# The last attention of an eight-block kernel: projections and output projection as two 64-column tiles, and a new order of the projections

**Profiler page.** The page is one execution under the profiler, slowest core; times in us unless marked ns, Lnnn a source line. Parts: engine busy times, 40 slices in busy tenths (PEclk is TensorE's granted clock), DMA queues, the critical chain, the costliest instruction groups (busy, mean ns, idle before and its releaser), DMA issues.

```text
span 4612.5 us, 80073 instructions
## 1 busy us (share of the span) xinstructions
PE 3994.3 (87%) x27039; PEld 2404.0 (52%) x27039; DVE 3159.4 (68%) x9004; ACT 2066.1 (45%) x4817; POOL 1524.9 (33%) x1291
## 2 busy tenths in 40 slices
PE   6898989899898996998868889898988989859995
PEld 3444445444454544875534444444444444439995
DVE  6777777778777773557746586767777686765555
ACT  1353645354454552322225455555555555534442
POOL 0010101010010103342015565646565555644553
PEclk7898999899999998999989999999999999979998
DMA  5122222122122107861128411212111121145666
GB/s 120 22 32 45 29 39 38 31 37 44 33 34 39 21 11 229 255 186 53 46 89 96 72 58 40 64 33 60 48 54 47 46 60 45 46 151 103 112 106 167
DMA packets 320349, 327.56 MB, mean 71 GB/s; under 512 B 161062, under 2 KB 253630, under 8 KB 318814
## 3 DMA queue, kind: packets, MB, share of 16 engines
q1 hardware_dynamic: 275898, 250.27, 21.4%
q0 software_dynamic: 39936, 70.87, 9.2%
q10 hardware_dynamic: 4112, 1.29, 0.2%
HBM read 182.56 MB, written 92.94 MB: 60 GB/s over the span
## 4 chain that ended last, share of the span: by engine, by line
PE 65%; DVE 23%; ACT 4%; issue 3%; DMA 2%; POOL 2%; SPq 2%; ACTq 0%; DVEq 0%; POOLq 0%
PE PS L2290 6%; PE PS L2810 6%; PE PS L2341 5%; PE PS L2305 4%; PE PS L850 4%; PE PS L2354 4%; DVE a_mm L1246 3%; PE PS L2821 3%; PE PS L817 3%; PE PS L790 3%; DVE PS L2621 2%; PE PS L2325 2%; PE PS L828 2%; PE PS L1754 2%; PE PS L636 2%
## 5 line engine op out<-in xcount | busy, mean ns | idle before, releaser
L1246 DVE TENSOR_REDUCE a_mm<-PS 128x4 f32<-128x512 f32 (+3 forms) x960 | 605.4, 650 | 283.2 <-PE PS L794 249.8
L2695 POOL TENSOR_TENSOR d_ef<-d_ef,d_soft 128x768 f32<-128x768 f32 (+3 forms) x512 | 639.8, 1259 | 363.4 <-DVE d_soft L2630 360.9
L999 ACT ACTIVATE a_PT<-PS 128x512 f32<-128x512 f32 x896 | 513.0, 601 | 496.6 <-PE PS L828 335.8
L2402 ACT ACTIVATE d_ef<-PS,d_soft 128x128 f32<-128x128 f32 (+3 forms) x1024 | 531.1, 525 | 407.5 <-DVE d_soft L2630 350.4
L2621 DVE CUSTOM_DVE_ANT_0 PS<-PS,d_cmask 128x128 f32<-128x128 f32 (+3 forms) x1024 | 481.8, 512 | 271.8 <-PE PS L2325 228.4
L2305 PE MATMUL PS<-W 64*128 64x128 f32 (+3 forms) x2048 | 421.4, 489 | 89.9 <-ACT d_ef L2402 71.7
L2413 ACT ACTIVATE d_tf<-PS 128x512 f32<-128x512 f32 (+1 forms) x384 | 201.8, 526 | 297.5 <-PE PS L2325 296.7
L2325 PEld LDWEIGHTS PS<-ident,d_ef 64*128 64x128 f32 x5120 | 220.7, 143 | 219.2 <-issue 86.9
L1453 POOL DMA_INDIRECT list<-a_tok,slots x64 | 63.4, 991 | 813.1 <-ACT a_PT L999 784.7
L2341 PE MATMUL PS<-d_tf,W 128*64 128x512 f32 x1280 | 324.1, 638 | 6.3 <-DVE d_tf L2639 6.2
L2325 PE MATMUL PS<-ident,d_ef 64*128 64x64 f32 x5120 | 237.1, 229 | 102.5 <-ACT d_tf L2413 37.1
(11 more groups left out here) (389 smaller groups left out, 7980.9 us busy)
## 6 DMA issues: line engine op xcount, KB each, us to landing
W<-W SPq DMA_DIRECT2D x768, 64.0 KB, 2.0
W<-in_exp SPq DMA_DIRECT2D x96, 384.0 KB, 4.7
e_xg<-xrow SPq DMA_DIRECT2D x144, 132.5 KB, 2.1
a_Q<-scr SPq DMA_DIRECT2D x384, 32.0 KB
yrow<-bc_ob SPq DMA_DIRECT2D x48, 256.0 KB, 5.3
W<-in_exp SPq DMA_DIRECT2D x16, 768.0 KB, 10.1
scr<-a_qsp SPq DMA_DIRECT2D x24, 384.0 KB, 3.0
acc<-in_zero POOLq DMA_DIRECT2D x34, 256.0 KB, 12.1
```

The lines of the kernel that those rows point to most:

```text
L999: e.activation(PT[:, 4 * (n % 2) + q4, :], RS.of(("exp", n, q4))[:, :], ACT.Exp, scale=S0).then_inc(act.sem, act.mark(("exp", n, q4)))
L1246: e.tensor_reduce(mm[:, i % 2, kind, c:c + len(gs)], RP.of(("top", b, u, kind, gs[0]))[:, 0:len(gs) * n].rearrange("p (g k) -> p g k", g=l ...
L2402: e.activation(ef[:, n % 7, r, 0:nk], S.of(("exp", n))[:, r, 0:nk], ACT.Exp, scale=-1.0, bias=nm[:, n % 7, r:r + 1], accum_out=zz[:, n % 7 ...
L2695: e.tensor_tensor(ef[:, n % 7, :, 0:nk], ef[:, n % 7, :, 0:nk], zr[:, n % 7, :].unsqueeze(2).to_broadcast([128, 2, nk]), ALU.mult).then_in ...
```

**Timings so far.**

- three timed runs: 4611.97, 4616.9, 4617.42 us (median 4616.9)
- span of the profiled execution: 4612.5 us; its own whole time is not given apart from it
- TensorE matmul busy: 3994.3 us, 87%
- TensorE weight load: 2404.0 us, 52% (beside the matmuls)
- VectorE: 3159.4 us, 68%
- ScalarE: 2066.1 us, 45%
- GpSimd: 1524.9 us, 33%
- mean granted TensorE clock: 0.930 of 2.4 GHz
- projections, L2290 with W as weights: 294.5 us busy, 640 records
- output projection, L2354: 265.4 us busy, 1024 records
- chain that ended last: TensorE 65%, VectorE 23%, ScalarE 4%

**Task.**

```
h = rms(x, ln_w)                               # 8 batches, S = 512, D = 256
q = (h @ wq).reshape(B, S, 32, 64)             # 32 heads of 64
k = (h @ wk).reshape(B, S, 8, 64)              # 8 key heads, 4 query heads share one
v = (h @ wv).reshape(B, S, 8, 64)
q, k = _rope(q, k)
scores = einsum('bqhd,bkhd->bhqk', q, k) / 8;  causal mask
o = einsum('bhqk,bkhd->bqhd', softmax(scores), v).reshape(B, S, 2048)
x = x + o @ wo
...                                            # then the experts, on rms(x, ff_ln_w)
```

**Change tried.** Three edits, all in `phase_d`.

The list of projections. In the numbers of the steps of a batch: v's second half of the positions moves from step 48 of the batch before to step 1; q from 6 to 5; k's second half from 3 to 13; q from 22 to 21 and from 38 to 37; and for the next batch k from 44 to 45, q from 54 to 53, v's first half from 46 to 61. Those at 9, 25, 41, 57 stay. Each step number is now 4m + 1, so the step before it ends in an output projection.

Projections and output projection are issued as two matmuls on 64 columns of weights each, whose results go to the lower and the upper 64 partitions of the same bank. The records double: 16 a projection, 16 an output projection.

```diff
             projects = []
             for b in range(-1, 8):
+                n = 64 * b + 1
                 if b >= 0:
-                    projects.append((64 * b + 3, ("k", b, 1)))
-                    projects += [(64 * b + 16 * hp + 6 + 3 * hh, ("q", 4 * b + hp + 1, hh)) for hp in range(3)
+                    projects += [(n, ("v", b, 1)), (n + 12, ("k", b, 1))]
+                    projects += [(n + 16 * hp + 4 + 4 * hh, ("q", 4 * b + hp + 1, hh)) for hp in range(3)
                                  for hh in range(2)]
                 if b < 7:
-                    n = 64 * b if b >= 0 else -64
-                    projects += [(n + 44, ("k", b + 1, 0)), (n + 46 if b >= 0 else 1, ("v", b + 1, 0)),
-                                 (n + 48 if b >= 0 else 2, ("v", b + 1, 1)),
-                                 (n + 54, ("q", 4 * b + 4, 0)), (n + 57, ("q", 4 * b + 4, 1))]
+                    projects += [(n + 44, ("k", b + 1, 0)), (n + 52, ("q", 4 * b + 4, 0)), (n + 56, ("q", 4 * b + 4, 1)),
+                                 (n + 60 if b >= 0 else 1, ("v", b + 1, 0))]
...
                         for k in range(2):
-                            if kind == "v":
-                                j = 2 * c + s
-                                l, r = hT2[:, b % 2, k, 128 * j:128 * j + 128], wv[:, k, :]
-                            else:
-                                w, o = (wq, 512 * (a % 4) + 256 * c) if kind == "q" else (wk, 256 * c)
-                                l, r = w[:, k, o + 128 * s:o + 128 * s + 128], hT2[:, b % 2, k, :]
-                            e.matmul(p[:, :], l, r, start=(k == 0), stop=(k == 1)
-                                     ).then_inc(pe.sem, pe.mark((kind, a, c, s)))
+                            for x in range(2):
+                                if kind == "v":
+                                    o = 128 * (2 * c + s) + 64 * x
+                                    l, r = hT2[:, b % 2, k, o:o + 64], wv[:, k, :]
+                                else:
+                                    w, o = (wq, 512 * (a % 4) + 256 * c) if kind == "q" else (wk, 256 * c)
+                                    o += 128 * s + 64 * x
+                                    l, r = w[:, k, o:o + 64], hT2[:, b % 2, k, :]
+                                e.matmul(p[64 * x:64 * x + 64, :], l, r, start=(k == 0), stop=(k == 1)
+                                         ).then_inc(pe.sem, pe.mark((kind, a, c, s)))
...
                     for g in range(4):
-                        e.matmul(Y, oT[:, J % 2, 128 * g:128 * g + 128], wo[:, hp, g, :],
-                                 start=(g == 0), stop=(g == 3)).then_inc(pe.sem, pe.mark(("out", J)))
+                        for x in range(2):
+                            at = 128 * g + 64 * x
+                            e.matmul(Y[64 * x:64 * x + 64, :], oT[:, J % 2, at:at + 64], wo[:, hp, g, :],
+                                     start=(g == 0), stop=(g == 3)).then_inc(pe.sem, pe.mark(("out", J)))
```

**Predicted.** TensorE, busy 87% of the span, was taken as the bound, so its time and work moved into its idle could pay. Terms -21.5 - 21 - 3.5 - 12 + 6.4 + 6.3 = -45.3 us took 4616.9 to 4571.5, range 4530 to 4604.

**Effect.** Run time went down by 0.74%.

The changed kernel took 4583.8 us (median of 4 runs, 4580.2 to 4586.2), the kernel before 4615.6 beside it; the ratio is 0.9926 with a 95% interval of 0.9912 to 0.9940. Forecast were 4571.5, with a range of 4530 to 4604. It became faster, by 32 us where 45 were forecast.

What follows compares the result with a forecast made beforehand.

Steps and rivals of the forecast that it cites:

- Part 1: Last attention, TensorE's array shape: grouping 64-column projections with output projections saves shape changes; -21.5 us, bounds -25 and -15.
- isolated projection: Projection not behind a group of its shape: two shape changes, 3.77 us against 3.44 behind an output projection; 52 places.
- The entry: Entering the 64-column shape is cheaper than entering the full one, by 0.04 us at each of 128 output projections.
- the two changes: Step 24: routing counts at full array now stand between two more shape changes, costing 0.3 us in each of 8 batches.
- Part 2: k's second half, step 3 to 13: fills TensorE idle, 0.4 us growth, 3.0 gained in each of 7 batches; -21 us.
- The side effect on the clock: Scores 12 to HT: with idle filled, TensorE's clock should stay at 2.4 GHz; 0.5 us a batch, -3.5 us.
- Part 3: First batch: earlier q projections give GpSimd's DMA waits a step or more of lead; -12 us, bounds 0 and -25.
- Part 4: Lateness: VectorE rotation waits after steps 5, 21, 37, 53, +6.4 us; exponential waits around steps 45 to 48, +6.3 us.
- Moved, but not absorbed: Rival: waits for exponentials and of the first batch follow the moved work; 4602 us, chance 0.17.
- More is gained: Rival: GpSimd never blocked, first batch loses 25 us of waits, lateness costs nothing; -74 us, 4543, chance 0.17.
- The weights rival: Rival: weight loads of 64-column pairs come into view in projections and output projections; +78 us, 4650, chance 0.05.
- The long run: Rival: output projection plus projection, 5.3 us without scores, runs other engines dry; 0.89 us at 60 places, 4612, chance 0.08.

Runs made afterwards that it cites:

- e1: Changed kernel's 64-column tiles alone, with the old kernel's list of projection steps; ratio 1.0000 to the kernel before.
- e5: Changed kernel with the output projection back at full width, projections still two 64-column tiles; ratio 0.9943 to the kernel before.
- e3: Changed kernel with k's second half put back from step 13 to step 3; ratio 0.9990 to the kernel before.
- e10: Changed kernel with k's second half at step 3 and half of its DMAs left out from the second batch on; ratio 0.9959 to the kernel before.
- e6: Changed kernel without the second contraction half of k's projection at step 13; ratio 0.9899 to the kernel before.

**Why the prediction was right, and where its terms were off.**

**Part 1 (forecast -21.5).** Right in kind and nearly in size. An isolated projection cost 3.73 us (step 5: 4.51 before, 0.78 after) and one behind an output projection 3.43 (step 4: 3.63 to 7.01, which is 3.38, with the 0.05 that the output projection saved). The difference is 0.29 before rounding, not 0.33: the 0.05 I charged to the following scores did not show (step 6: 4.22 and 4.23). The entry is worth 0.05, not 0.04 (step 4 is 3.63 before and 3.58 in e1). The routing counts' step grew by 0.16 although its output projection saved 0.05, so the two changes cost 0.21, where I took 0.3. Together 52 x 0.29 + 8 x 0.2 + 128 x 0.05 - 8 x 0.21 = 21.4 us. That this is the forecast's figure is partly luck, since the errors of the terms cancel. The 0.20 a step in e5 supports the mechanism.

**Part 2 (forecast -21 and -3.5).** The size held, 3.0 us a batch between e3 and the changed kernel; the step "3.43 us of TensorE work, 0.4 of growth" did not. With k in them, steps 12 to 16 grow by 1.1 us (e10 19.0, changed 20.1), so 2.3 is absorbed. Another 2.2 us (e3 21.2, e10 19.0) is a gain that I left out of the sum: k's DMAs no longer stand before q's, and I named that relief without pricing it; some of the 2.2 may be the clock's. The side effect on the clock was wrong in sign. In my stretch it rose from 0.87 to 0.91. But behind HT it now falls in five of six batches, where it fell in one of six before, and steps 17 and 18 take 7.84 us on average where they took 6.28: +1.6 us a batch, not -0.5. The fourth batch, from which I read, was that one.

**Part 3 (forecast -12).** This failed. The wait of TensorE for GpSimd stayed (29.3 and 30.9 us), and so did GpSimd's, which I had expected to be shorter by a third or more. The first stretch lost 7.0 us, of which about 4.5 are what any batch lost; the rest is within the scatter of the first stretch. I read the wait as set by the distance between projections, but the landing of q's DMAs was set by the fills. The rows that would have told it, the DMA share per stretch of the first batch (1.00 from 2480 to 2520 us before), I did not weigh. My terms gave the first stretch about 14 us (12 and its share of the others, an estimate), so this is the larger part of the 8 to 13 us by which the forecast time was too low.

**Part 4 (forecast +6.4 and +6.3).** The wait for VectorE's rotation at steps 6, 22, 38 and 54 hardly came: those steps kept 4.22 us, with 0.1 at step 38 (forecast 0.2 each). The waits of steps 44 to 48 came to 1.2 us a batch (forecast 0.9), but step 43 shrank by 0.45 more than its projection's 3.73, as a wait of 0.83 before k's projection went; that I had not counted.

**The batch as a whole.** All terms together gave a batch 4.5 us, and 4.5 were measured. That is luck in part: the relief of the DMAs, 2.2 us that I did not price, stands against 2.1 by which the clock came out worse than I took it. And the lower end of the range was added up wrongly: the bounds of the parts come to -81 us, 4536, not -88.

**The rivals.** "Moved, but not absorbed" fell for later batches and is near the truth for the first. "More is gained" fell with the first batch's waits, which stayed. The weights rival fell with the equal 0.43 steps and the 1.78 us output projection; the rule of the Trainium skill on which it rested (TensorE: Matmul & The Clock Gate, The mechanism) does not hold for these column tiles, as the trace shows 16 loads inside 1.49 us beside matmuls of the same rows. The long run fell: steps 6, 22 and 54 took what they took before, and step 38 0.1 us more.

What stays open: why the first stretch differs by up to 19 us among kernels with equal fills, and what decides in which batch the clock is low in steps 17 and 18.

**What to carry to other kernels.**

Put groups of the same array shape next to each other and read the price off the trace as a difference of starts: here 0.29 us for an isolated group. When work moves, charge every queue that it leaves as well as the one that it joins: about half of what k's move gained before the clock took its part (2.2 of 4.5 us a batch) is put down to DMAs that no longer held GpSimd. And ask of a wait for a DMA what else fills the DMA engines before you ask who issued it late; spreading 34 background fills took 0.5% off the old kernel and 0.8% off the changed one, where the whole change took 0.7%.

**What the runs showed of the hardware.**

Two 64-column tiles on the same 128 rows load weights beside each other's matmuls: 16 loads and 16 matmuls of 256 columns in 1.78 us, against 1.83 for 8 and 8 at full width.

In the fourth batch of the changed kernel an idle of 2.1 us before HT was followed by a granted clock of 0.60 over the next 8.5 us, a mix of 1.2 and 2.4 GHz, in which value products that else take 2.80 us took 4.30. The idle alone does not decide it: in the second batch the same wait of 2.10 us was followed by a clock of 1.00, and so it was in three batches of e6.

```profile
2666.80:2675.30 8.50, 7.50 (x89) 1.00 0.17 51
```

Step 18 takes 4.4 us at the full clock, as in five of six batches of e5, and 6.3 to 6.7 where the clock is low, as in five of six batches of the changed kernel.

Background DMAs can hold up small ones. With a fill in every step the DMA share was 0.95 and 0.80 in the two stretches of 20 us before GpSimd's longest wait, in which it stood 21.5 us until q's transfers had landed. With one in every second step (e4) the shares were 0.41 and 0.44, and TensorE's wait for GpSimd fell from 30.9 to 5.4 us.
